# Moving the sine product of the rotation, the later normalisations and the top-k masks from VectorE to GpSimd in a three-block decoder layer

### Which function is being tuned?

```python
h = layernorm(x)
q, k, v = h @ Wq, h @ Wk, h @ Wv                      # 16 query heads, 4 key heads, 64 each
q, k = rope(q), rope(k)                                # x * cos + rotate_half(x) * sin
v = v * sigmoid(h @ Wvg + bvg)
s = einsum('blhd,bsd->blhs', h @ Wqi, h @ Wki) + bi    # 4 index heads
I = einsum('blh,blhs->bls', sigmoid(h @ Wwi), sigmoid(s))
idx = top_k(I, 64)
p = softmax(q . k[idx] * 64 ** -0.5)
x = x + ((p . v[idx]) * sigmoid(h @ Wog + bog)) @ Wo
x = x + cross_attention(layernorm(x), ctx, gp, mask)
x = x + experts(layernorm(x))
```

### What was edited?

The sine product leaves VectorE: ScalarE copies the 320 rotated columns out of PSUM with their halves swapped, GpSimd multiplies the copy by the sine in place, then adds as before. VectorE's cosine product of the same tile now also waits for ScalarE's copy. GpSimd takes the normalised rows of all batches but the first (also those of the two that open cross-attention), and all eight masks. Both lists of stages are new orders of the same stages.

```diff
+        swapped = sem("swapped")
...
@@ block.gpsimd, kind == "b_pj"
+                    pool.wait_ge(swapped, n + 1)
+                    here = t2[:, t, :].rearrange("p (h d) -> p h d", d=D)
+                    link(nc.gpsimd.tensor_tensor(here, here, cs[:, t, 1, :].unsqueeze(1).broadcast_to([P, RG + 1, D]),
+                                                 ALU.mult))
                     nc.gpsimd.tensor_tensor(rs[:, g % 2, t, ROT:ROT + D], t1[:, t, RG * D:ROT], t2[:, t, RG * D:ROT], ALU.add)
                     nc.gpsimd.tensor_tensor(rs[:, g % 2, t, 0:ROT], t1[:, t, :], t2[:, t, :], ALU.add).then_inc(summed, 1)
+                elif kind in ("a_xn", "x_xn", "y_xn"):
+                    n, row = {"a": (k, k), "x": (batches, 0), "y": (batches + 1, 1)}[kind[0]]
+                    if n:
+                        pool.wait_ge(rstd_ready, n + 1)
+                        fa.wait_full(pool, ("x_xt", k) if kind == "y_xn" else ("a_xt", n - 1))
+                        for t in range(T):
+                            nc.gpsimd.tensor_scalar(xn[:, t, :], x1[:, row, t, :], mv[:, t, 0:1], rstd[:, t:t + 1],
+                                                    ALU.subtract, ALU.mult).then_inc(xn_ready, 1)
+                elif kind == "b_mk":
+                    t, = a
+                    pool.wait_ge(struck[t], (k + 1) * NTK)
+                    if k:
+                        fb.wait_drained(pool, ("s", k - 1, G * T - T + t, 1))
+                    nc.gpsimd.tensor_scalar(mb[:, t, :], score[:, t, :], TAKEN / 2, MASKED, ALU.is_ge, ALU.mult)\
+                        .then_inc(mask_made[t], 1)
...
@@ block.scalar
+                elif kind == "b_pj":
+                    g, t = a
+                    n = (k * G + g) * T + t
+                    fb.wait_full(act, s)
+                    if n >= T:
+                        act.wait_ge(summed, n - 1)
+                    nc.scalar.activation(t2[:, t, :].rearrange("p (h s d) -> p h s d", s=2, d=D // 2),
+                                         fb.bank(s)[:, 0:ROT].rearrange("p (h s d) -> p h s d", s=2, d=D // 2)[:, :, ::-1, :],
+                                         ACT.Copy).then_inc(swapped, 1)
...
@@ block.vector, kind == "b_pj"
                     fb.wait_full(dve, s)
+                    dve.wait_ge(swapped, n + 1)
...
-                    r5 = ps[:, 0:ROT].rearrange("p (h s d) -> p h s d", s=2, d=D // 2)
-                    o5 = t2[:, t, :].rearrange("p (h s d) -> p h s d", s=2, d=D // 2)
                     nc.vector.tensor_tensor(t1[:, t, :].rearrange("p (h d) -> p h d", d=D),
                                             ps[:, 0:ROT].rearrange("p (h d) -> p h d", d=D),
-                                            cs[:, t, 0, :].unsqueeze(1).broadcast_to([P, RG + 1, D]), ALU.mult)
-                    nc.vector.tensor_tensor(o5, r5[:, :, ::-1, :],
-                                            cs[:, t, 1, :].rearrange("p (s d) -> p s d", s=2).unsqueeze(1)
-                                            .broadcast_to([P, RG + 1, 2, D // 2]), ALU.mult).then_inc(turned, 1)
+                                            cs[:, t, 0, :].unsqueeze(1).broadcast_to([P, RG + 1, D]), ALU.mult)\
+                        .then_inc(turned, 1)
...
@@ SELF_ORDER, a piece of batch 1 (the whole list is new)
-    b_pj.1.1.0 b_pj.1.1.1 b_kx.1.0 a_r0.1.5 a_xt.2 a_m1.1.2 b_g.0.4 b_g.0.5 a_r1.1.2 a_m0.1.6 a_m1.1.3 a_r0.1.6
+    b_e.0.7 b_pj.1.1.0 b_g.0.4 b_pj.1.1.1 b_o.0.4 b_o.0.5 a_xt.2 a_m0.1.5 b_g.0.5 a_r1.1.0 a_r0.1.5 b_h.0.4 a_m1.1.1
...
@@ CROSS_ORDER, a piece of batch 1 (the whole list is new)
-    c_r.2.0 f_rt.1.7 c_xt.3 c_p.2.1.0 f_rt.1.8 c_e.2.2.0 c_e.2.2.1 f_rt.1.9 f_rt.1.10 f_rt.1.11 f_gv.1.1 f_gu.1.2
+    f_gu.1.1 c_xn.3 c_v.2 c_r.2.0 c_kv.3 c_p.2.1.0 c_p.2.1.1 c_p.2.2.0 c_e.2.2.0 f_cp.1 f_gv.1.0 f_gv.1.1 f_rt.1.5
...
```

More of the change, by code:

```diff
@@ L146 @@
 SELF_ORDER = ordered("""
[L147 to L161, removed]
@@ L162 @@
-    a_m0.1.2 a_m1.1.0 a_norm.2 a_r0.1.2 b_m.0.7.1 a_r1.1.0 b_s.0.7 b_t.0.4.0 b_t.0.4.1 a_m0.1.3 b_e.0.7 a_r0.1.3
-    a_m1.1.1 b_og.1.0 b_og.1.1 a_m0.1.4 b_t.0.5.0 a_xn.2 b_n.0.6 a_r0.1.4 a_r1.1.1 b_h.0.2 b_h.0.3 b_t.0.5.1 a_m0.1.5
-    b_pj.1.1.0 b_pj.1.1.1 b_kx.1.0 a_r0.1.5 a_xt.2 a_m1.1.2 b_g.0.4 b_g.0.5 a_r1.1.2 a_m0.1.6 a_m1.1.3 a_r0.1.6
-    b_og.1.2 b_n.0.7 b_t.0.6.0 b_o.0.4 a_r1.1.3 a_m1.1.4 b_o.0.5 b_pj.1.2.0 a_iq.2 b_qx.1.0 a_m0.1.7 a_vg.2.0
-    b_pj.1.2.1 a_r0.1.7 a_r1.1.4 a_m1.1.5 b_mk.1.0 b_m.1.0.0 b_m.1.0.1 b_t.0.6.1 b_t.0.7.0 b_t.0.7.1 a_r1.1.5 b_h.0.4
@@ L167 @@
[L167 to L205, removed]
+    a_ns.0.0 a_ns.0.1 a_ns.0.2 a_ns.0.3 a_ns.0.4 a_norm.0 a_xn.0 w_split.0.0 a_xt.0 w_split.0.1 w_split.0.2
+    w_split.0.3 w_split.0.4 w_split.0.5 a_iq.0 a_wt.0 a_ik.0 a_vg.0.0 a_vg.0.1 b_pj.0.0.0 a_s0.0.0 a_si.0.0 a_s0.0.1
@@ new lines @@
+    a_s0.0.2 a_s0.0.3 a_m0.0.0 a_r0.0.0 a_th.0.0.0 a_th.0.0.1 w_split.0.6 b_pj.0.0.1 b_pj.0.1.0 a_th.0.1.0 a_th.0.1.1
+    a_s1.0.0 a_s1.0.1 a_ns.1.0 a_m0.0.1 a_ns.1.1 a_ns.1.2 a_s1.0.2 a_s1.0.3 a_ns.1.3 a_r0.0.1 a_m1.0.0 w_split.0.7
+    a_m0.0.2 a_si.0.1 a_ns.1.4 a_r0.0.2 a_r1.0.0 a_m0.0.3 b_qx.0.0 a_norm.1 a_r0.0.3 a_m1.0.1 a_m0.0.4 a_r0.0.4
+    w_split.0.8 a_m0.0.5 a_r1.0.1 a_xn.1 a_m1.0.2 b_kx.0.0 a_r0.0.5 a_r1.0.2 a_m0.0.6 a_m1.0.3 a_r1.0.3 b_og.0.0
+    b_og.0.1 a_r0.0.6 a_m1.0.4 a_m0.0.7 w_split.0.9 a_r1.0.4 a_r0.0.7 a_m1.0.5 b_mk.0.0 a_r1.0.5 b_pj.0.1.1 b_pj.0.2.0
@@ new lines @@
+    a_m1.0.6 b_m.0.0.0 b_m.0.0.1 b_mk.0.1 a_r1.0.6 b_og.0.2 b_og.0.3 a_xt.1 a_m1.0.7 a_r1.0.7 b_n.0.0 b_e.0.0 b_s.0.0
+    b_pj.0.2.1 b_qx.0.1 b_kx.0.1 a_vg.1.0 a_vg.1.1 b_m.0.1.0 b_m.0.1.1 b_m.0.2.0 b_n.0.1 a_ik.1 b_e.0.1 b_s.0.1
+    b_s.0.2 b_pj.0.3.0 a_wt.1 b_m.0.2.1 b_t.0.0.0 a_iq.1 b_qx.0.2 b_kx.0.2 b_e.0.2 a_ns.2.0 b_pj.0.3.1 b_m.0.3.0
+    b_t.0.0.1 b_t.0.1.0 b_t.0.1.1 b_m.0.3.1 b_n.0.2 b_m.0.4.0 a_si.1.0 a_th.1.0.0 b_e.0.3 b_m.0.4.1 a_s0.1.0 a_s0.1.1
+    b_n.0.3 a_s0.1.2 b_s.0.3 a_s0.1.3 b_s.0.4 a_th.1.0.1 b_o.0.0 b_o.0.1 b_g.0.0 b_g.0.1 b_kx.0.3 a_ns.2.1 b_e.0.4
@@ new lines @@
+    b_t.0.2.0 b_n.0.4 b_pj.1.0.0 b_pj.1.0.1 b_qx.0.3 b_m.0.5.0 b_t.0.2.1 b_t.0.3.0 a_th.1.1.0 a_th.1.1.1 b_t.0.3.1
+    a_si.1.1 b_h.0.0 b_s.0.5 b_s.0.6 b_m.0.5.1 b_m.0.6.0 b_m.0.6.1 b_o.0.2 b_o.0.3 a_ns.2.2 a_m0.1.0 a_r0.1.0 a_ns.2.3
+    a_m0.1.1 b_h.0.1 a_r0.1.1 b_n.0.5 b_g.0.2 b_g.0.3 a_m0.1.2 b_e.0.5 b_e.0.6 a_norm.2 b_s.0.7 b_m.0.7.0 b_m.0.7.1
+    b_og.1.0 a_ns.2.4 a_ns.3.0 a_r0.1.2 b_h.0.2 b_h.0.3 b_t.0.4.0 a_s1.1.0 b_t.0.4.1 b_og.1.1 a_m0.1.3 a_xn.2 a_s1.1.1
+    a_r0.1.3 a_s1.1.2 b_t.0.5.0 b_qx.1.0 a_m0.1.4 b_t.0.5.1 b_kx.1.0 a_s1.1.3 b_n.0.6 b_n.0.7 a_r0.1.4 a_m1.1.0
@@ new lines @@
+    b_e.0.7 b_pj.1.1.0 b_g.0.4 b_pj.1.1.1 b_o.0.4 b_o.0.5 a_xt.2 a_m0.1.5 b_g.0.5 a_r1.1.0 a_r0.1.5 b_h.0.4 a_m1.1.1
+    b_og.1.2 b_t.0.6.0 b_t.0.6.1 b_h.0.5 a_r1.1.1 a_m0.1.6 a_m1.1.2 a_iq.2 b_t.0.7.0 a_r0.1.6 a_r1.1.2 a_ik.2 a_m1.1.3
+    b_mk.1.0 a_m0.1.7 a_r0.1.7 b_t.0.7.1 b_pj.1.2.0 b_pj.1.2.1 b_h.0.6 a_r1.1.3 b_g.0.6 b_o.0.6 b_g.0.7 a_m1.1.4
+    b_o.0.7 a_r1.1.4 a_ns.3.1 a_si.2.0 a_m1.1.5 a_th.2.0.0 b_m.1.0.0 a_th.2.0.1 b_s.1.0 b_h.0.7 b_e.1.0 b_m.1.0.1
+    a_ns.3.2 a_r1.1.5 a_m1.1.6 a_r1.1.6 b_n.1.0 b_mk.1.1 b_pj.1.3.0 b_pj.1.3.1 a_m1.1.7 a_r1.1.7 b_qx.1.1 a_wt.2
@@ new lines @@
+    a_vg.2.0 b_w1a.0 a_ns.3.3 b_w1b.0 a_ns.3.4 b_kx.1.1 a_vg.2.1 b_m.1.1.0 b_m.1.1.1 b_m.1.2.0 b_m.1.2.1 b_m.1.3.0
+    b_s.1.1 b_n.1.1 b_m.1.3.1 b_e.1.1 b_s.1.2 b_s.1.3 b_t.1.0.0 b_t.1.0.1 b_e.1.2 a_s0.2.0 a_s0.2.1 a_s0.2.2 a_norm.3
+    b_w0.0 b_kx.1.2 a_s0.2.3 b_qx.1.2 b_qx.1.3 b_kx.1.3 b_n.1.2 b_t.1.1.0 a_m0.2.0 b_m.1.4.0 b_t.1.1.1 a_r0.2.0
+    b_g.1.0 b_n.1.3 a_si.2.1 b_e.1.3 b_e.1.4 b_m.1.4.1 x_ns.3.0 a_m0.2.1 a_xn.3 a_th.2.1.0 b_s.1.4 b_g.1.1 a_r0.2.1
+    a_m0.2.2 b_o.1.0 b_o.1.1 a_r0.2.2 b_pj.2.0.0 b_pj.2.0.1 a_s1.2.0 a_s1.2.1 a_m0.2.3 b_t.1.2.0 b_n.1.4 a_s1.2.2
@@ new lines @@
+    a_s1.2.3 a_th.2.1.1 a_m1.2.0 a_r0.2.3 b_og.1.3 b_t.1.2.1 a_r1.2.0 b_t.1.3.0 b_t.1.3.1 a_xt.3 b_m.1.5.0 b_m.1.5.1
+    b_m.1.6.0 b_m.1.6.1 a_m1.2.1 b_h.1.0 a_r1.2.1 b_h.1.1 b_e.1.5 b_e.1.6 a_m0.2.4 b_g.1.2 a_m1.2.2 b_s.1.5 b_s.1.6
+    b_g.1.3 b_n.1.5 a_r0.2.4 a_m0.2.5 b_o.1.2 b_o.1.3 b_h.1.2 b_h.1.3 a_r1.2.2 a_r0.2.5 a_ik.3 b_og.2.0 a_m0.2.6
+    a_m1.2.3 b_n.1.6 b_og.2.1 a_vg.3.0 a_r1.2.3 b_pj.2.1.0 b_qx.2.0 b_pj.2.1.1 a_r0.2.6 b_t.1.4.0 a_m1.2.4 b_t.1.4.1
+    b_t.1.5.0 a_vg.3.1 a_m0.2.7 b_t.1.5.1 a_r1.2.4 a_wt.3 x_ns.3.1 b_m.1.7.0 a_m1.2.5 b_s.1.7 b_o.1.4 b_m.1.7.1
@@ new lines @@
+    a_r1.2.5 a_m1.2.6 b_o.1.5 a_r1.2.6 b_e.1.7 b_n.1.7 b_mk.2.0 b_g.1.4 b_g.1.5 b_kx.2.0 a_r0.2.7 b_t.1.6.0 b_pj.2.2.0
+    a_m1.2.7 b_h.1.4 a_iq.3 b_kx.2.1 a_r1.2.7 b_pj.2.2.1 b_qx.2.1 b_t.1.6.1 b_t.1.7.0 b_t.1.7.1 b_m.2.0.0 b_m.2.0.1
+    a_th.3.0.0 b_mk.2.1 a_si.3.0 b_h.1.5 b_m.2.1.0 b_n.2.0 b_m.2.1.1 b_m.2.2.0 b_m.2.2.1 b_e.2.0 b_e.2.1 b_s.2.0
+    b_s.2.1 b_s.2.2 b_o.1.6 b_o.1.7 a_s0.3.0 b_n.2.1 b_g.1.6 b_g.1.7 a_s0.3.1 a_s0.3.2 a_s0.3.3 b_qx.2.2 x_ns.3.2
+    x_ns.3.3 a_th.3.0.1 a_m0.3.0 b_og.2.2 b_h.1.6 b_h.1.7 b_t.2.0.0 b_pj.2.3.0 b_e.2.2 b_w1a.1 b_pj.2.3.1 b_w1b.1
@@ new lines @@
```

(40 more changed lines are left out.)

81 lines of the change are left out of this document (40 added, 41 removed).

### Where does the old version spend its time?

How to read it: one execution, slowest core, us unless ns; L and a number is a source line. 1 busy time by engine, 2 the same in 40 slices (tenths; PEclk the granted TensorE clock), 3 DMA queues, 4 the chain that set the end, 5 groups by cost and what they waited for, 6 DMA issues and landing times. The chain is left out here.

```text
span 395.8 us, 9960 instructions; the slowest of 8 cores (394.4 to 395.8 us)
## 1 busy us (share of the span) xinstructions
PE 362.0 (91%) x3040; PEld 317.2 (80%) x3040; DVE 346.8 (88%) x1440; ACT 264.4 (67%) x872; POOL 211.7 (53%) x345
## 2 busy tenths in 40 slices
...
## 3 DMA queue, kind: packets, MB, share of 16 engines
...
## 5 line engine op out<-in xcount | busy, mean ns | idle before, releaser
L458 POOL TENSOR_TENSOR s_sm<-s_sm,s_rinv 128x512 f32<-128x512 f32 x64 | 65.1, 1040 | 37.0 <-DVE s_rinv L935 36.9
L621 ACT ACTIVATE s_sm<-s_sm,s_nm 128x256 f32<-128x256 f32 x128 | 63.3, 504 | 7.2 <-DVE s_nm L926 7.2
L926 DVE CUSTOM_DVE_ANT_0 s_sm<-s_ps,s_mb 128x256 f32<-128x256 f32 x128 | 46.6, 419 | 0.7 <-issue 0.2
L1564 ACT ACTIVATE w_raw<-w_raw,nmx 128x120 f32<-128x120 f32 x112 | 42.5, 383 | 3.7 <-PEq L215 3.7
L1945 PE MATMUL x_ps<-x_x2th,wh 128*128 128x256 f32 (+1 forms) x136 | 40.2, 296 | 1.7 <-DVE x_x2tl L1672 1.5
L1945 PE MATMUL x_ps<-x_x2th,wl 128*128 128x256 f32 (+1 forms) x136 | 38.3, 281 | 0.0
L1945 PE MATMUL x_ps<-x_x2tl,wh 128*128 128x256 f32 (+1 forms) x136 | 38.3, 281 | 0.0
L635 ACT ACTIVATE s_pt<-s_ps 128x512 f32<-128x512 f32 x64 | 35.4, 600 | 4.1 <-PE s_ps L1146 2.8
L1506 POOL TENSOR_TENSOR x_hrl<-x_hf,x_hrh 128x256 fp32r<-128x256 f32 x32 | 22.9, 735 | 27.5 <-ACT x_hrh L1620 27.4
L1146 PE MATMUL s_ps<-idn,s_sm 128*128 128x128 f32 x256 | 34.6, 276 | 0.3 <-DVE s_nm L926 0.3
L967 PE MATMUL s_ps<-s_pt,s_va 128*64 128x256 f32 x256 | 33.7, 403 | 0.0
...
## 6 DMA issues: line engine op xcount, KB each, us to landing
...
```

What stands on the lines that cost most here:

```text
L458: nc.gpsimd.tensor_tensor(two, two, rinv[:, u % DEEP, 2 * j:2 * j + 2].unsqueeze(2) .broadcast_to([P, 2, L]), ALU.mult).then_inc(pr_ready[ ...
L621: ins = nc.scalar.activation(sm[:, u % DEEP, h, :], sm[:, u % DEEP, h, :], ACT.Exp, bias=nm[:, u % DEEP, h:h + 1], scale=-1.0, accum_out=r ...
L926: ins = nc.vector.tensor_tensor_reduce(out=sm[:, u % DEEP, h, :], in0=fb.bank(s)[:, i * L:(i + 1) * L], in1=mb[:, t, :], scale=-SCALE, sca ...
L1564: ins = nc.scalar.activation(lm[:, t, h, :], lm[:, t, h, :], ACT.Exp, bias=nmx[:, t, h:h + 1], scale=-1.0, accum_out=sm[:, t, h:h + 1])
```

### What were the times without the change?

| | before |
|---|---|
| median of 3 runs | 401.38 us (398.07 to 401.49) |
| the profiled execution | 397.56 us, span of its slowest core 395.8 us |
| TensorE busy | 362.0 us (91%) |
| VectorE busy | 346.8 us (88%) |
| ScalarE busy | 264.4 us (67%) |
| GpSimd busy | 211.7 us (53%) |

### What was expected?

The prediction took VectorE to set the pace in self-attention and TensorE to be busy throughout in the experts. Of 22 us off VectorE it counted on 9: 401.4 - 9 = 392 us, with a range of 382 to 404.

### Faster or slower?

Change in run time: +1.8%.

The changed kernel takes 407.29 us (median of 4 runs, 406.43 to 407.76), against 401.44 us for the kernel before in the same comparison (4 runs, 398.07 to 413.88): a ratio of 1.0184, 95% interval 1.0146 to 1.0222. It is slower, by 1.5 to 2.2%; the forecast was 392 us, faster.

The account below looks back on a forecast made before the run.

Parts of the forecast that it names:

- its zero for the order of the later blocks: Blocks behind self-attention: the prediction counted on nothing, neither gain nor loss, from the new order of their stages.
- Four to five tenths of VectorE's 22 us come back, 9 us: Self-attention: of 22 us taken off VectorE only 9 us shorten the kernel, since three engines then stand near 85%.
- VectorE sets the pace there: Self-attention: VectorE is busy 29.19 and 28.89 of 30 us, ScalarE at most 24.47, GpSimd 22.00.
- 15.4 + 4.2 + 2.5 us of listed durations: VectorE's forecast loss of work: sine products 15.4 us, ten of twelve normalised rows 4.2, masks 2.5.
- 35 us: GpSimd's forecast extra work: 32 sine products at 0.87 us, 28 us, plus 18 small operations of at most that each.
- three engines said to stand near 85%: Self-attention, per 30 us after the change: VectorE about 26.5, ScalarE 26 and GpSimd 24, all in order.
- The way to the other side that was named: Self-attention: 32 rotations each stall 0.9 us beyond VectorE's saving, about 408 us; slower by over 1% had chance 0.17.

### Why was the prediction wrong?

**The main cause of the slower time is the new order of the blocks behind self-attention.** The prediction counted on nothing from it. Put into the old kernel alone, the new CROSS_ORDER made it 6.3 us longer (401.6 against 395.3 us of span), and with the old one put back into the changed kernel 5.2 of the 8.4 us were gone (398.5 against 403.7). The part behind self-attention takes 149.3 to 150.0 us in all six traces with the old order and 155.9 and 156.6 in the two with the new one. In the experts of the first three batches TensorE was idle for 1.0 of 102 us before, and for 4.7 of 106.5 after; in the new order it meets softmax rows, routing weights and normalised rows before they are made, and each of the three stretches is 1.2 to 1.7 us longer. So the step of the prediction that failed here is its zero for the order of the later blocks, and it makes up most of the net loss: both lists were new, and TensorE, by the trace the busiest engine of the block, had next to no idle time to win back. (The new order of self-attention costs more by itself, 12.3 us, but the moves give 9.1 us of that back, as below.) VectorE is busy there too, for 32.6 of 35.9 and 33.9 of 36.4 us before, so which of the two engines limits a stretch is not settled.

**"Four to five tenths of VectorE's 22 us come back, 9 us" failed too, in self-attention.** The reading that VectorE sets the pace there is borne out in part: it was idle for 25.9 of 246.2 us, 15.4 of them in the first 30 us and from 210 to 240 us, where ScalarE is the busiest after TensorE:

```profile
210.00:240.00 30.00, 28.01 (x228) 21.07 (x227) 23.96 (x120) 27.57 (x88) 23.66 (x35) 0.94 0.09 25
```

That taking work off VectorE gives the time back did not hold. Its busy time in self-attention fell by 14.9 us, not by the 22.1 that 15.4 + 4.2 + 2.5 us of listed durations made. Successive instructions overlap: the cosine product began at 154.41 us in the trace before and the sine product at 154.81, 0.40 us apart, though each is listed with 0.48; and without the 50 instructions that moved, that trace has 205.7 us of VectorE's busy time in place of 220.3, 14.6 less. And self-attention ended 3.7 us later, because VectorE's idle time there rose by 18.7 us, from 25.9 to 44.6. Its waits are now many small ones on three engines: for ScalarE's high halves, copies and exponentials, for masks and low halves from GpSimd, for scores from TensorE. These are some of them in the changed kernel:

```profile
DVE s_on L974 <- POOL s_otl L492: 4.0, 3, 2.7
...
DVE s_ktl L854 <- ACT s_kth L642: 3.6, 2, 2.4
...
DVE s_sm L951 <- PE s_ps L992: 3.6, 3, 1.9
```

The runs give a ladder of spans from the old kernel to the new one. The kernel before takes 395.3 us; with the new order of self-attention (six masks placed for VectorE) 407.6, so the order costs 12.3; with the sine product moved as well 401.7, a gain of 5.9; with the rows and masks moved too 398.5, a gain of 3.2; with the new order of the later blocks 403.7, a loss of 5.2. So the 9 us are real only against the new order (407.6 to 398.5 is 9.1), which gives 12.3 us away first, and in the old order the same moves cost 19 to 29 us. The prediction took the old order as the point from which a saving is counted. Why the new order of self-attention costs 12.3 us with the old assignment is settled in part only: VectorE's twelve normalisations, held up by GpSimd's instructions, kept it busy for 9.9 us and not 4.5, and the rest stays open.

**GpSimd's price was mis-sized.** The prediction put 35 us on it: 28 for the sine products, and 18 small operations of at most 0.87 us each. Its own bound of 0.87 gives up to 15.7 us for these and 44 in all; the 35 leaves 7 us for them, which no row gave. They took 20.8 us (1.226 us for each tile of normalised rows, 1.075 for each mask), against 6.7 us on VectorE. With the sine product's 27.9 that is 48.7 us, and GpSimd's busy time in self-attention grew by 207.1 - 155.7 = 51.4 us; the rest lies in instructions that it had before. Of the three engines said to stand near 85%, GpSimd came to 28.36 of 30 us, 95%, in one stretch. What such a load costs is indicated by a run that took 17.8 us of GpSimd's work away, by making the sine product on 64 of the 320 columns: 4.1 us of span. With the rows and masks back on VectorE the kernel was 3.2 us longer, not shorter, so taking these back is no remedy for their price.

**What was right.** ScalarE's 32 copies took 0.444 us each (0.45 forecast) and the sine product on GpSimd 0.873 (0.87). The way to the other side that was named, VectorE waiting for ScalarE's copy and the softmax for GpSimd's queue at 32 rotations, with 408 us, has nearly the right time by luck, for another reason: in the changed kernel the cosine product waits 4.4 us in all, where 32 times 0.9 us would be 28.8. (The 408 also comes out only if the saved 22.1 us are taken off these 28.8; a stall of 0.9 us "beyond what is saved" would make 430.) It is nearer to what happened when the moves were put into the old orders: there that product waits 18.7 us, of which only 5.1 are put down to ScalarE's copy, and the masked scores 14.1 us for a mask.
